# Deviation times routing bias plus z in one VectorE instruction for each tile

**Profile.** One profiled execution on the slowest core, in us unless ns is written; L12 is line 12 of the kernel. 1 busy time (PEld: TensorE's weight loads), 2 busy tenths in 40 slices (PEclk: granted clock), 3 DMA queues, 4 the chain that ended last, 5 costly groups with the idle time before them and its releaser, 6 DMA issues.

```text
span 148.0 us, 3148 instructions
## 1 busy us (share of the span) xinstructions
PE 134.3 (91%) x903; PEld 109.5 (74%) x903; DVE 129.8 (88%) x574; ACT 112.0 (76%) x376; POOL 87.4 (59%) x148
## 2 busy tenths in 40 slices
PE   0989789999989999999999999999999999987950
PEld 0567567889878879887988798879877986966620
DVE  6878969989797999999999999789878898899953
ACT  3656395987978799889978997999699948755360
POOL 6320806641919595859586957687556764347652
PEclk9999999999999999999999999999999999999997
DMA  3732340000000000200020002000200010000024
GB/s 96 186 122 73 87 126 4 2 0 0 0 7 0 2 0 0 75 0 0 2 71 7 0 0 71 4 0 0 71 2 4 2 71 0 4 0 0 2 71 142
DMA packets 5266, 4.83 MB, mean 33 GB/s; under 512 B 594, under 2 KB 5250, under 8 KB 5250
## 3 DMA queue, kind: packets, MB, share of 16 engines
q1 hardware_dynamic: 5104, 4.51, 10.0%
q10 hardware_dynamic: 146, 0.13, 0.3%
HBM read 2.54 MB, written 2.10 MB: 31 GB/s over the span
## 4 chain that ended last, share of the span: by engine, by line
PE 71%; DVE 15%; ACT 5%; POOL 2%; issue 2%; DMA 2%; POOLq 1%; DVEq 0%; ACTq 0%
PE ps_s L1321 10%; PE ps_a L1341 9%; PE ps_z L1364 5%; PE ps_b L1341 4%; PE ps_a L1331 4%; PE ps_c L1341 4%; PE ps_b L1331 3%; PE ps_s L1352 2%; PE ps_c L1331 2%; PE ps_c L1310 2%; PE ps_z L1377 2%; PE ps_s L1310 2%; PE ps_d L1300 2%; PE ps_d L1298 2%; PE ps_d L1299 2%
## 5 line engine op out<-in xcount | busy, mean ns | idle before, releaser
L432 ACT ACTIVATE probs<-ps_s,neg_max 128x256 f32<-128x256 f32 x60 | 25.3, 488 | 9.7 <-DVE neg_max L669 9.6
L669 DVE TENSOR_REDUCE neg_max<-ps_s 128x2 f32<-128x512 f32 x30 | 20.3, 681 | 1.2 <-PE ps_s L1321 1.1
L1321 PE MATMUL ps_s<-qk_t 64*128 64x256 f32 x120 | 17.6, 413 | 0.0
L1341 PE MATMUL ps_a<-v_all,probs_t 128*128 128x129 f32 x120 | 16.5, 280 | 0.0
L1341 PEld LDWEIGHTS ps_a<-v_all,probs_t 128*128 128x128 f32 x120 | 14.6, 191 | 2.0 <-issue 2.0
L689 DVE SCALAR_TENSOR_TENSOR x_all<-y_all,rsy,x_all 128x128 f32<-128x128 f32 x32 | 14.0, 462 | 1.3 <-POOL rsy L294 0.7
L1321 PEld LDWEIGHTS ps_s<-qk_t 64*128 64x128 f32 x120 | 10.8, 194 | 5.1 <-issue 4.3
L279 POOL TENSOR_TENSOR turn<-qk,sin_x 128x256 f32<-128x256 f32 x15 | 11.0, 735 | 2.5 <-ACT qk L418 2.1
L282 POOL TENSOR_TENSOR qk<-qk,cos_x 128x256 f32<-128x256 f32 x15 | 11.6, 775 | 1.2
L290 POOL TENSOR_TENSOR inv_norm<-norm,power 128x4 f32<-128x4 f32 x7 | 7.2, 1027 | 8.4 <-DVE norm L738 8.4
L306 POOL TENSOR_TENSOR std<-ve,root 128x4 f32<-128x4 f32 x7 | 7.1, 1019 | 8.2 <-DVE ve L710 8.2
(11 more groups left out here) (338 smaller groups left out, 436.8 us busy)
## 6 DMA issues: line engine op xcount, KB each, us to landing
x_all<-x SPq DMA_DIRECT2D x7, 256.0 KB, 2.7
out<-x_all SPq DMA_DIRECT2D x7, 256.0 KB, 2.1
x_all<-x SPq DMA_DIRECT2D x2, 128.0 KB, 2.7
out<-x_all SPq DMA_DIRECT2D x2, 128.0 KB, 1.7
w_raw<-w_attn ACTq DMA_DIRECT2D x1, 128.0 KB, 2.7
w_raw<-w_attn SPq DMA_DIRECT2D x1, 128.0 KB, 2.9
bo_bp<-vectors SPq DMA_DIRECT2D x1, 80.0 KB, 3.4
ffn_raw<-w_ffn SPq DMA_DIRECT2D x1, 71.5 KB
```

The lines of the kernel that those rows point to most:

```text
L432: last = act.activation(probs[:, u, j, :], scores_of(n, u)[:, j * T:(j + 1) * T], ACT.Exp, bias=neg_max[:, u, j:j + 1])
L669: dve.tensor_reduce(neg_max[:, u, :], scores_of(n, u)[:, :].rearrange("p (j k) -> p j k", j=TILES), AX.X, ALU.max, negate=True).then_inc(m ...
L1321: last = pe.matmul(scores_of(n, 2 * b + h)[:, j * T:(j + 1) * T], qk_t[r, b, 0, j * P:(j + 1) * P], qk_t[r, b, 1, :], start=True, stop=True)
L1341: last = pe.matmul(unit_of(n, u)[:, j * VW:(j + 1) * VW], probs_t[:, u, i, j * P:(j + 1) * P], v_all[:, at:at + VW], start=(i == 0), stop= ...
```

**Old kernel.**

- median of 3 runs: 149.54 us
- profiled execution, its own time: 149.75 us
- its span: 148.0 us
- busy PE / DVE / ACT / POOL: 134.3 / 129.8 / 112.0 / 87.4 us
- chain that ended last: PE 71%, DVE 15%, ACT 5%, POOL 2%
- granted TensorE clock: 0.993

**Reference program.**

```
x = x + layernorm(attention(layernorm(x)))          # 16 sequences of 256 rows, 128 wide
xn = layernorm(x)                                    # (x - mean) / std
proj = l2norm(xn @ Wp.T + bp)                        # 32 columns
logits = proj @ simn * scale                         # 4 experts of ranks 1, 2, 4, 8
ret = softmax(logits), kept for the largest alone
x = x + layernorm(xn @ W.T + sum_e ret_e * (xn @ Wd_e.T @ Wu_e.T))
```

**Modification.** The product of bias and std of its own (`scaled_bias`, `end_bias`) goes, with its tiles and semaphores. The sum becomes one instruction for each tile, two for each half of a pair: it reads the bias, one column of std as a scalar for each partition, and z in PSUM. The sum now waits for std itself.

```diff
@@ -710,16 +710,13 @@
                 dve.scalar_tensor_tensor(ve2[:, :], tmp2[:, 1, :], 1.0 / E, tmp2[:, 2, :], ALU.mult, ALU.add).then_inc(var2, 1)
 
 
-            def scaled_bias(n):
+            def add_bias(n, k):
                 dve.wait_ge(std_ready, n + 1)
-                dve.tensor_tensor(bias_s[:, :, :], bias_b[:, :].unsqueeze(1).to_broadcast([P, PT, RW]),
-                                  std2[:, :].unsqueeze(2).to_broadcast([P, PT, RW]), ALU.mult).then_inc(scaled, 1)
-
-            def add_bias(n, k):
-                dve.wait_ge(scaled, n + 1)
                 dve.wait_ge(r_done, n * 2 + k + 1)
-                dve.tensor_tensor(route[:, 2 * k:2 * k + 2, :], z_of(n, k)[:, :, 0:RW],
-                                  bias_s[:, 2 * k:2 * k + 2, :], ALU.add).then_inc(route_ready, 1)
+                for t in (2 * k, 2 * k + 1):
+                    last = dve.scalar_tensor_tensor(route[:, t, :], bias_b[:, :], std2[:, t:t + 1], z_of(n, k)[:, t % 2, 0:RW],
+                                                    ALU.mult, ALU.add)
+                last.then_inc(route_ready, 1)
 
             def rank_wide(row):
                 return row[:, :].unsqueeze(2).to_broadcast([P, PT, RANK])
@@ -818,17 +815,13 @@
                 dve.tensor_scalar(least_e[:, h], ve_e[:, h], 1e-24, None, ALU.mult)
                 dve.tensor_scalar(eps_e[:, h], ve_e[:, h], EPS, None, ALU.mult).then_inc(guards_e, 1)
 
-            def end_bias(k):
-                h = half(k)
+            def end_add_bias(k):
                 dve.wait_ge(std_ready_e, k + 1)
-                dve.tensor_tensor(bias_e[:, h, :], bias_b[:, :].unsqueeze(1).to_broadcast([P, 2, RW]),
-                                  std_e[:, h].unsqueeze(2).to_broadcast([P, 2, RW]), ALU.mult).then_inc(scaled_e, 1)
-
-            def end_add_bias(k):
-                h = half(k)
-                dve.wait_ge(scaled_e, k + 1)
                 dve.wait_ge(r_done_e, k + 1)
-                dve.tensor_tensor(route_e[:, h, :], ps_ze[k][:, :, 0:RW], bias_e[:, h, :], ALU.add).then_inc(route_ready_e, 1)
+                for t in (2 * k, 2 * k + 1):
+                    last = dve.scalar_tensor_tensor(route_e[:, t, :], bias_b[:, :], std_e[:, t:t + 1], ps_ze[k][:, t % 2, 0:RW],
+                                                    ALU.mult, ALU.add)
+                last.then_inc(route_ready_e, 1)
 
             def half_wide(row, k):
                 return row[:, half(k)].unsqueeze(2).to_broadcast([P, 2, RANK])
@@ -1149,8 +1142,6 @@
                     weights_sum(a, 2)
                 if a == 0:
                     later_weights(2)
-                if last_:
-                    scaled_bias(a - 1)
                 if now:
                     add_head(a, 2, 0)
                 if last_:
@@ -1201,7 +1192,6 @@
             gates(LAST - 2)
             add_head(LAST, 2, 0)
             add_head(LAST, 2, 1)
-            scaled_bias(LAST - 1)
             weights_sum(LAST, 3)
             add_head(LAST, 3, 0)
             add_head(LAST, 3, 1)
@@ -1232,10 +1222,8 @@
             end_variance(1)
             pick(LAST - 1)
             end_guards(1)
-            end_bias(0)
             end_add_bias(0)
             shares(LAST - 1)
-            end_bias(1)
             sum_exps(LAST - 1)
             end_top(0)
             invert_sum(LAST - 1)
```

More of the change, by code:

```diff
@@ L101, in layer @@
         std2, least2, eps2 = sb("std2", [P, PT]), sb("least2", [P, 2, PT]), sb("eps2", [P, 2, PT])
-        x2_t, bias_s, route = sb("x2_t", [P, PT, P]), sb("bias_s", [P, PT, RW]), sb("route", [P, PT, RW])
+        x2_t, route = sb("x2_t", [P, PT, P]), sb("route", [P, PT, RW])
         proj_sq, norm2, inv_norm = sb("proj_sq", [P, PT, PROJ]), sb("norm2", [P, PT]), sb("inv_norm", [P, PT])
@@ L113, in layer @@
         ve_e, std_e, least_e, eps_e = sb("ve_e", [P, PT]), sb("std_e", [P, PT]), sb("least_e", [P, PT]), sb("eps_e", [P, PT])
-        x2t_e, bias_e, route_e = sb("x2t_e", [P, PT, P]), sb("bias_e", [P, PT, RW]), sb("route_e", [P, PT, RW])
+        x2t_e, route_e = sb("x2t_e", [P, PT, P]), sb("route_e", [P, PT, RW])
         sq_e, norm_e, inv_e = sb("sq_e", [P, PT, PROJ]), sb("norm_e", [P, PT]), sb("inv_e", [P, PT])
@@ L168, in layer @@
         vary, rstdy, x2_ready = sem("vary"), sem("rstdy"), sem("x2_ready")
-        link2, var2, std_ready, least_ready, scaled = sem("link2"), sem("var2"), sem("std_ready"), sem("least_ready"), sem("scaled")
+        link2, var2, std_ready, least_ready = sem("link2"), sem("var2"), sem("std_ready"), sem("least_ready")
         x2t_done, x2t_out, r_done, route_ready = sem("x2t_done"), sem("x2t_out"), sem("r_done"), sem("route_ready")
@@ L183, in layer @@
             sem("gated_ready_e"), sem("dt_done_e"), sem("dt_out_e"), sem("z_done_e"), sem("varz_e"), sem("eps_z_e"), sem("rstdz_e"))
-        link_e, gap_e, square_e, guards_e, scaled_e = sem("link_e"), sem("gap_e"), sem("square_e"), sem("guards_e"), sem("scaled_e")
+        link_e, gap_e, square_e, guards_e = sem("link_e"), sem("gap_e"), sem("square_e"), sem("guards_e")
         topped_e, below_ready_e, summed_e, keyed_e, key_topped_e, chosen_e = (
```

**Outcome.** New time over old: 1.0064, so slower.

The changed kernel takes 150.58 us (median of 6 runs, 150.43 to 150.59) against 149.56 us before; the ratio is 1.0064, with a 95% interval of 1.0053 to 1.0075. It is slower by 1.0 us. The profiled execution took 150.58 us where that of before, 0.2 us above its median, took 149.75 us, so the two traces can account for 0.8 us of it.

What follows compares the result with a forecast made beforehand. TensorE was taken to bound the passes, hiding VectorE's change there, and VectorE the end. The end's +0.2 - 0.1 us, up to +0.25, on 149.56 us gave a forecast of 149.7 us, range 149.35 to 150.05.

Steps and rivals of the forecast that it cites:

- The price of the new instruction: Each new VectorE sum over 62 columns takes about 275 ns; a pair about 0.47 us where one sum took 0.28.
- Nothing acts in the passes, since the chain names TensorE alone: In the passes, VectorE's work counts only if it makes TensorE wait; no effect that can show in the time.
- VectorE's balance in a pass is a small saving: Per pass the 0.60 us product goes, two sums become pairs 0.2 us longer each; TensorE hides the small saving.
- The end, +0.2 - 0.1 us: Sum after the pair before last's projection 0.2 us longer; last pair's first half 0.1 us earlier; up to +0.25 in all.

**Why the prediction was wrong.**

Forecast were 149.7 us, no change that can be measured, and a range up to 150.05; measured were 150.58 us.

**The main cause** is the place of the added time in each pass. The second sum of a pass, of bias and z for a half of a pair, starts when TensorE's second projection ends, and as two instructions it holds VectorE 0.39 us in place of 0.20. A later wait for TensorE takes up VectorE's own delay, but ScalarE has by then started its softmax late for it, its exponentials for the routing come late (by 0.48 us in a pass whose second sum had started 0.30 us late), and VectorE waits for them (0.20 us idle, 0.05 before) ahead of the gates and the residual that TensorE transposes. The transposes of the residual came out longer for it in three passes (0.63 to 0.65 us in place of 0.52 to 0.55) and those of the gates in five (0.15 to 0.17 in place of 0.11), together 0.56 us, and the program was 0.53 us behind after the passes. With the second sum alone split in the passes and the product kept, the kernel took 150.6 us against 149.61, and the transpose of the gates that closes the passes came 0.54 us late; with the first sum alone split, the same instructions cost nothing there (that transpose came 0.09 us early), with VectorE busy as long (130.7 and 130.6 us).

**The second cause** is a standstill of VectorE ahead of the last pair's second sum, 0.33 us longer from the instruction ahead of it than before, which comes with six more instructions in VectorE's list ahead of it and not with what they do. Six idle memsets at the start of the list brought it into the kernel before; the changed kernel with eight of its memsets moved to GpSimd lost it and took 150.31 us in place of 150.58. With both causes the last residual came 0.82 us late in the trace. The other 0.2 us of the 1.0 us between the medians is no step of the changed kernel's trace: the profiled run of the kernel before took 149.75 us, for a median of 149.56.

Point by point:

- *The price of the new instruction* was right: 275 ns estimated, 267 to 276 measured, a pair 0.47 us. The source was another form of the same kind of instruction in the profile before, scaled by columns.
- *"Nothing acts in the passes, since the chain names TensorE alone"* failed, and with it the forecast. The chain gives a piece of an engine its length with the wait in it when that wait is short. The four transposes of x2, the rows with the attention's residual added, stood there with 0.52 to 0.55 us in three passes and with 0.44 in the later ones, all in the profile before: VectorE was already the later of the two there, and no more slack was left.
- *"VectorE's balance in a pass is a small saving"* was right as a sum (129.8 us busy before, 129.7 after) and wrong as an argument. The product of bias and std that went lay ahead of a wait for TensorE, where the saving turned into idle time (the wait before the second sum grew from 0.20 to 0.33 us); what was added lay behind it.
- *The end, +0.2 - 0.1 us* came out near its total, with terms that were not all right. The second sum of the pair before last is 0.18 us longer (0.47 for 0.29 us), as forecast; the last pair gives 0.22 us back ahead of its second sum (0.64 us late, then 0.42) where 0.1 was forecast. That its second sum is longer too, 0.45 for 0.27 us, stood in no term, and later waits took it up: with the end alone changed the last residual came 0.02 us late in the trace, and the kernel took 149.67 us against 149.61, a ratio of 1.0016 (0.9998 to 1.0033).
- *The standstill* was in no step of the forecast.

What the standstill waits for was not settled, but the traces show where in the list it lies. With the semaphore instructions counted, the instruction that stands still is VectorE's 576th in all five kernels that have it. The kernel with six memsets also stands still, for nothing that is named, at its 64th (0.44 us) and its 192nd (0.12 us): the three places lie 128 and 384 apart. In all eight traces one packet of 8192 bytes, on a DMA queue that the profile calls "instruction", starts 0.6 to 0.7 us after VectorE's 576th instruction, whichever that is; in the changed kernel it is the only packet from 138.6 to 138.8 us (packets, MB, share of the 16 DMA engines):

```profile
q14 instruction: 1, 0.01, 16.6%
```

The Trainium skill, in "Runtime: NRT & Kernel Launch", section "Instruction fetch mechanics", says that an engine's instructions are refilled in blocks of 256 while it runs on, and that the cost of crossing a block is mostly hidden. A border between blocks would fit the rows, with two differences: the places seen here are 128 apart, and the crossing was not hidden at this sum. It does not always cost: in the kernel with the end alone changed and in the one with eight memsets moved, VectorE's 576th instruction starts without a pause. No packet moves on that queue during the standstill itself, so that a block came late is an inference.

**What to carry to other kernels.**

Ask of each instruction that goes or comes which wait it stands ahead of, or behind: time saved ahead of a wait for another engine is idle time, time added behind it can be passed on, here by way of a third engine, and a balance over the pass hides both. In a chain that names one engine throughout, compare the lengths of the same piece from pass to pass: a piece that is longer in some passes than in others holds a wait, and its releaser has no slack. And where two kernels differ in their number of instructions, look for a new "issue" wait before the difference is put down to the change; a few idle instructions at the start of that engine's list show whether its length alone brings it on.

**What the runs showed of the hardware.**

An instruction that multiplies by a scalar per partition and adds 62 columns out of PSUM takes 275 ns, as long as a sum of two tensors over 124 columns (about 280 ns), so that splitting a sum by tiles doubled the time for which it holds the engine (0.39 us for 0.20) although it halved the columns of each instruction.

VectorE stood still for 0.25 to 0.27 us at the last pair's second sum, there the 576th instruction of its list, in all five kernels whose list was six instructions longer ahead of it, at times from 137.25 to 138.18 us. In the three whose list was as long as before or two shorter there, VectorE did not stand still at this instruction.

In the one trace with six memsets at the start of VectorE's list the passes began 0.46 us ahead (42.34 for 42.80 us), by two normalisations that took 1.29 us in place of 1.70; the other seven traces have 42.71 to 42.80 us. Whether the memsets did it is open, as the kernel before was 0.7 us faster in 4 of 20 runs without any change. A shift of the start is thus worth as much as half of the effect under study, and the offsets of both traces at a common instruction tell the two apart.
